# A routed block: the table of each slot's token as sums of fp32 products on the chip

## What was changed

VectorE makes two 128x128 fp32 matrices for each tile of tokens: `place_hot` has a 1 where a token's slot lies within its chunk of 128 slots, and `chunk_token` the token's number less 2048 in the column of its chunk. TensorE multiplies the two and adds up over the 16 tiles in PSUM, so that the sum plus 2048 is the token of each slot, or 2048 where there is none. VectorE then copies one column of the table per expert tile to the list that gather and scatter use. The products are done in the draining steps. The DRAM table, its clearing, its scatters and the loads from it are gone; the clearing of the gather buffers stands in the setup.

```diff
-    table_dram = nc.dram_tensor("token_of_slot", ...)
+    CHUNKS = E * BIN // P
+    ROUND = 1.5 * (1 << 23)
 # SyncE
-            for p in range(2):
-                sp.wait_ge(scattered[p], NT // 2 * 16)
...
-                    row = sp.value_load(plan[0:1, 1, bass.ds(j.n, 1)], ...)
-                    sp.dma_start(idx[j.of(RING)][:], table_dram[bass.ds(row, P), :]).then_inc(idx_in[j.of(RING)], 16)
 # GpSimd, setup_rest
-                then(pool.memset(no_token[:], TOKENS))
-                pool.dma_start(table_dram..., no_token[:]).then_inc(table_clear, 16)
+                nc.gpsimd.iota(chunk_int[:], pattern=[[1, CHUNKS]], base=int(ROUND), ...)
+                nc.gpsimd.iota(place_int[:], pattern=[[1, P]], base=0, ...)
+                pool.memset(slot_offset[:], -63.5).then_inc(slot_offset_ready, 1)
+                for i in range(RING):
+                    pool.memset(tok[i][:], 0.0).then_inc(tok_clear, 1)
 # GpSimd, attention
-                t = step.tile(-6)
-                if t:
-                    if 2 <= t.n < NT - 2:
-                        pool.wait_ge(scattered[t.of(2)], t.turn(2) * 16)
-                    nc.gpsimd.tensor_copy(token[own(t.n)][:], token_ids[:, bass.ds(t.n, 1)])...
-                    pool.wait_ge(slot_ready, t.n + 1)
-                    nc.gpsimd.indirect_dma_start(table_dram, ...slot..., token...)
             attention_steps.run(attention)
-            for i in range(RING):
-                pool.memset(tok[i][:], 0.0).then_inc(tok_clear, 1)
             pool.wait_ge(tok_clear, RING)
+            for p in range(2):
+                pool.wait_ge(x2n_stored[p], NT // 2 * 16)
+            pool.wait_ge(x2_stored, NT * 16)
 # VectorE, attention
+                if tr:
+                    dve.wait_ge(slot_summed, tr.n + 1)
+                    nc.vector.tensor_scalar(chunk_up[:], slot_f[:], 1.0 / P, ROUND, ALU.mult, ALU.add).then_inc(chunk_found, 1)
...
+                if tr:
+                    dve.wait_ge(chunk_found, tr.n + 1)
+                    nc.vector.tensor_scalar(chunk_rows[:], chunk_up[:], ROUND, float(P), ALU.subtract, ALU.mult).then_inc(rows_found, 1)
...
                 if tr:
-                    dve.wait_ge(slot_summed, tr.n + 1)
-                    if 2 <= tr.n < NT - 2:
-                        dve.wait_ge(scattered[tr.of(2)], tr.turn(2) * 16)
-                    nc.vector.tensor_copy(slot[own(tr.n)][:], slot_f[:]).then_inc(slot_ready, 1)
+                    dve.wait_ge(rows_found, tr.n + 1)
+                    nc.vector.tensor_scalar(place_hot[:, tr.n, :], place_row[:], chunk_rows[:, 0:1], slot_f[:, 0:1],
+                                            ALU.add, ALU.is_equal).then_inc(place_ready, 1)
+                    nc.vector.tensor_scalar(chunk_token[:, tr.n, :], chunk_row[:], chunk_up[:, 0:1], token_under[:, tr.n:tr.n + 1],
+                                            ALU.is_equal, ALU.mult).then_inc(index_ready, 1)
 # VectorE, behind attention
+            dve.wait_ge(table_done, NT)
+            nc.vector.tensor_scalar(slot_token[:, 0:CHUNKS], ps_S[:, 512:512 + CHUNKS], float(TOKENS), None, ALU.add).then_inc(table_read, 1)
...
+            def find_idx(j):
+                chunk = dve.value_load(plan[0:1, 1, j.n:j.n + 1], ...)
+                nc.vector.tensor_copy(idx[:, j.n:j.n + 1], slot_token[:, bass.ds(chunk, 1)]).then_inc(idx_ready, 1)
 # VectorE, experts
                     dve.wait_ge(gathered[j.of(RING)], (j.turn(RING) + 1) * 16)
-                    nc.vector.tensor_copy(out_idx[j.of(RING)][:], idx[j.of(RING)][:]).then_inc(idx_kept, 1)
+                if step.tile(GATHER_AHEAD):
+                    find_idx(step.tile(GATHER_AHEAD))
...
             dve.wait_ge(plan_ready, 1)
+            dve.wait_ge(table_read, 1)
+            for n in range(GATHER_AHEAD - 1):
+                find_idx(Tile(n))
 # TensorE
+        TABLE_TILES = {NT + 1: range(0, 6), NT + 2: range(6, 12), NT + 3: range(12, 14), NT + 4: range(14, 15), NT + 5: range(15, NT)}
+            def list_tokens(tiles):
+                for n in tiles:
+                    ...
+                    nc.tensor.matmul(ps_S[:, 512:512 + CHUNKS], place_hot[:, n, :], chunk_token[:, n, :], start=n == 0, stop=n == NT - 1, ...)
                     nc.tensor.matmul(ps_T[:, RANK:RANK + E], before_bf[:], onehot[:], start=True, stop=False)
-                    nc.tensor.matmul(ps_T[:, RANK:RANK + E], ones_bf[:], seen[:], start=False, stop=True).then_inc(rank_done, 1)
+                    nc.tensor.matmul(ps_T[:, RANK:RANK + E], ones_bf[:], seen[:], start=False, stop=False)
+                    nc.tensor.matmul(ps_T[:, RANK:RANK + E], ones_bf[0:1, :], slot_offset[:], start=False, stop=True).then_inc(rank_done, 1)
+                if step.base in TABLE_TILES:
+                    list_tokens(TABLE_TILES[step.base])
```

More of the change, by code:

```diff
@@ L97, in flamingo_block @@
     rows_dram = nc.dram_tensor("token_rows", (TOKENS, ROW), F32, kind="Internal").ap()
-    table_dram = nc.dram_tensor("token_of_slot", (E * BIN + (NM - NT) * P, 1), U32, kind="Internal").ap()
     b2_dram = nc.dram_tensor("b2_parts", (3, E * D), BF16, kind="Internal").ap()
@@ L127, in flamingo_block @@
         token_ids = sb("token_ids", [P, NT], I32)
-        no_token = sb("no_token", [P, E * BIN // P + NM - NT], U32)
+        chunk_int, chunk_row = sb("chunk_int", [P, CHUNKS], I32), sb("chunk_row", [P, CHUNKS])
+        place_int, place_row = sb("place_int", [P, P], I32), sb("place_row", [P, P])
+        token_under = sb("token_under", [P, NT])
+        slot_offset = sb("slot_offset", [1, E], BF16)
         wq_sb, wk_sb, wv_sb, wo_sb = (sb(f"w{n}_sb", [P, D]) for n in "qkvo")
@@ L188, in flamingo_block @@
         slot_f = sb("slot_f", [P, 1])
-        slot = [sb(f"slot{i}", [P, 1], U32) for i in range(4)]
-        token = [sb(f"token{i}", [P, 1], U32) for i in range(4)]
+        chunk_up, chunk_rows = sb("chunk_up", [P, 1]), sb("chunk_rows", [P, 1])
+        place_hot = sb("place_hot", [P, NT, P])
+        chunk_token = sb("chunk_token", [P, NT, CHUNKS])
+        slot_token = sb("slot_token", [P, CHUNKS + NM - NT], U32)
         half_down = sb("half_down", [1, E])
@@ L198, in flamingo_block @@
         iota_j = sb("iota_j", [1, NM])
-        iota_row = sb("iota_row", [1, NM])
         past = sb("past", [1, NM, E])
@@ L204, in flamingo_block @@
         plan = sb("plan", [1, 2, NM], I32)
-        idx = [sb(f"idx{i}", [P, 1], U32) for i in range(RING)]
-        out_idx = [sb(f"out_idx{i}", [P, 1], U32) for i in range(RING)]
+        idx = sb("idx", [P, NM], U32)
         tok = [sb(f"tok{i}", [P, ROW]) for i in range(RING)]
@@ L227, in flamingo_block @@
         ld_c = [sem(f"ld_c{i}") for i in range(2)]
-        table_clear, bias_out, bias_in = sem("table_clear"), sem("bias_out"), sem("bias_in")
+        bias_out, bias_in = sem("bias_out"), sem("bias_in")
         pool_step, consts, v_clear, ident_ready = sem("pool_step"), sem("consts"), sem("v_clear"), sem("ident_ready")
@@ L245, in flamingo_block @@
             sem(n) for n in ("logits_done", "top_done", "logits_read", "neg_top_done", "gate_summed", "score_done", "scale_done"))
-        onehot_done, rank_done, slot_summed, slot_ready, seen_done, token_ready = (
-            sem(n) for n in ("onehot_done", "rank_done", "slot_summed", "slot_ready", "seen_done", "token_ready"))
+        onehot_done, rank_done, slot_summed, chunk_found, rows_found, place_ready, index_ready, table_done, seen_done = (
+            sem(n) for n in ("onehot_done", "rank_done", "slot_summed", "chunk_found", "rows_found", "place_ready", "index_ready",
+                             "table_done", "seen_done"))
         x2n_stored = [sem(f"x2n_stored{i}") for i in range(2)]
         x2_stored = sem("x2_stored")
-        scattered = [sem(f"scattered{i}") for i in range(2)]
-        half_down_ready, rows_planned = sem("half_down_ready"), sem("rows_planned")
+        half_down_ready, table_read, idx_ready, slot_offset_ready = (
+            sem(n) for n in ("half_down_ready", "table_read", "idx_ready", "slot_offset_ready"))
         count_done, plan_ready = sem("count_done"), sem("plan_ready")
-        idx_kept = sem("idx_kept")
-        idx_in = [sem(f"idx_in{i}") for i in range(RING)]
         gathered = [sem(f"gathered{i}") for i in range(RING)]
@@ L266, in flamingo_block @@
         expert_steps = Steps(NM, ahead=1, behind=1)
-        expert_loads = Steps(NM, ahead=0, behind=0)
         expert_scatters = Steps(NM, ahead=GATHER_AHEAD, behind=0)
@@ L276, in flamingo_block @@
         ps_Y = [ps_PT[:, 0:D], ps_PT[:, 512:512 + D]]
-        def own(n):
-            return n % 2 + (2 if n >= NT - 2 else 0)
         def v_tile(t):
@@ L348, in _ @@
             attention_steps.run(attention)
-            for p in range(2):
-                sp.wait_ge(scattered[p], NT // 2 * 16)
[L353 to L362, removed]
-                    sp.dma_start(idx[j.of(RING)][:], table_dram[bass.ds(row, P), :]).then_inc(idx_in[j.of(RING)], 16)
```

(67 more changed lines are left out.)

## The program it belongs to

```python
x = x + tanh(g_xattn) * attention(layernorm(x), context, mask)   # 16 heads of 8
h = layernorm(x)
gates = softmax((h @ w_red) @ normalised(wg).T, axis=1)
idx = argmax(gates, axis=1)                                      # the token's expert
y = gelu(h @ w1[idx] + b1[idx]) @ w2[idx] + b2[idx]              # 128 -> 512 -> 128
x = x + tanh(g_ffn) * y * gates[idx]
```

## Baseline

| what | value |
|---|---|
| time, median of 3 runs | 229.27 us (228.06 to 230.61) |
| profiled execution: own time, span | 228.89 us, 227.2 us |
| busy: PE, DVE, ACT, POOL | 175.7, 130.8, 103.8, 125.3 us |
| gathers, L492 (POOL) | 23, 1031 ns each |
| scatters to the table, L473 (POOL) | 16, 1035 ns each |
| scatters to the output, L485 (POOL) | 23, 1031 ns each |
| 22 to 124 us of the span: PE, DVE busy | 94.60, 87.16 us |
| 136 to 158 us of the span: PE, DVE busy | 5.76, 6.62 us |

### Its profile

The page is one execution under the profiler, slowest core; times in us unless marked ns, Lnnn a source line. Parts: engine busy times, 40 slices in busy tenths (PEclk is TensorE's granted clock), DMA queues, the critical chain, the costliest instruction groups (busy, mean ns, idle before and its releaser), DMA issues.

```text
span 227.2 us, 5018 instructions
## 1 busy us (share of the span) xinstructions
PE 175.7 (77%) x1430; PEld 140.8 (62%) x1430; DVE 130.8 (58%) x541; ACT 103.8 (46%) x329; POOL 125.3 (55%) x214
## 2 busy tenths in 40 slices
PE   0886999999996999999988630260599999999760
PEld 0652567788764778767767420350499999878650
DVE  2526387888996999999888834700124343423210
ACT  2332356677663677666545213000155565554420
POOL 5537633555277455676643543601757777777760
PEclk9999999999999999999999855587589999999997
DMA  3161022222035333433327110000322221220000
GB/s 102 33 171 50 4 59 61 62 70 72 23 78 66 82 55 71 61 77 70 71 23 122 47 37 16 12 0 0 89 69 59 63 63 44 72 56 22 27 19 0
DMA packets 18771, 12.37 MB, mean 54 GB/s; under 512 B 7180, under 2 KB 15889, under 8 KB 18744
## 3 DMA queue, kind: packets, MB, share of 16 engines
q1 hardware_dynamic: 15928, 8.58, 17.9%
q0 software_dynamic: 2384, 3.27, 5.4%
q10 hardware_dynamic: 432, 0.20, 0.3%
HBM read 9.70 MB, written 3.72 MB: 59 GB/s over the span
## 4 chain that ended last, share of the span: by engine, by line
PE 41%; DVE 17%; issue 13%; DMA 12%; POOL 5%; another core or an unknown queue 1%; ACT 1%; POOLq 1%; SPq 0%; DVEq 0%
PE ps_O L976 9%; DMA token_of_slot<-token,slot 9%; PE ps_PT L1086 5%; PE ps_S L931 5%; PE ps_T L1067 4%; DVE under_max L739 4%; DVE row_max L733 4%; POOL out_dram L485 3%; PE ps_QKV L1067 3%; PE ps_PT L940 3%; DMA tok<-token_rows,idx 3%; DVE o_sb L704 2%; PE ps_M L992 2%; PE ps_T L996 2%; DVE recip L686 1%
## 5 line engine op out<-in xcount | busy, mean ns | idle before, releaser
L976 PE MATMUL ps_O<-v_st,probsT 128*128 128x108 f32 x256 | 37.1, 279 | 0.7 <-ACT probsT L517 0.7
L517 ACT COPY probsT<-ps_PT 128x512 f32<-128x512 f32 x32 | 18.6, 586 | 35.0 <-PE ps_PT L940 35.0
L976 PEld LDWEIGHTS ps_O<-v_st,probsT 128*128 128x128 f32 x256 | 32.6, 193 | 2.3 <-ACT probsT L517 1.7
L492 POOL DMA_INDIRECT tok<-token_rows,idx x23 | 23.7, 1031 | 18.5 <-DMA idx<-token_of_slot 12.4
L473 POOL DMA_INDIRECT token_of_slot<-token,slot x16 | 16.6, 1035 | 28.7 <-issue 24.8
L485 POOL DMA_INDIRECT out_dram<-res,out_idx x23 | 23.7, 1031 | 9.9 <-issue 6.1
L587 ACT COPY tokT<-ps_S 128x128 f32<-128x128 f32 x23 | 6.1, 265 | 44.6 <-PE ps_S L1075 44.6
L1086 PE MATMUL ps_PT<-w_sb,hidT 128*128 x184 | 25.1, 279 | 1.0 <-issue 0.8
L931 PE MATMUL ps_S<-k_st,qT 32*64 32x256 f32 x256 | 23.0, 432 | 3.1 <-remote 1.8
L733 DVE TENSOR_REDUCE row_max<-ps_S 128x8 f32<-128x512 f32 x32 | 20.6, 686 | 7.1 <-PE ps_S L931 6.7
L1086 PEld LDWEIGHTS ps_PT<-w_sb,hidT 128*128 128x128 f32 x184 | 22.4, 191 | 2.3 <-issue 2.0
(11 more groups left out here) (154 smaller groups left out, 368.8 us busy)
## 6 DMA issues: line engine op xcount, KB each, us to landing
w_sb<-in_w_b_dram SPq DMA_DIRECT2D x8, 258.0 KB, 3.0
w_sb<-in_w_dram SPq DMA_DIRECT2D x8, 256.0 KB, 3.4
token_rows<-x_all SPq DMA_DIRECT2D x16, 66.0 KB, 3.6
cT<-in_ctx_T_dram SPq DMA_DIRECT2D x16, 64.0 KB, 2.1
token_rows<-x2n SPq DMA_DIRECT2D x16, 64.0 KB, 4.7
x_all<-in_x_dram SPq DMA_DIRECT2D x1, 768.0 KB, 5.2
idx<-token_of_slot SPq DMA_DIRECT2D x23, 0.5 KB, 2.0
tok<-token_rows,idx POOLq DMA_INDIRECT x23, 2.9
```

The lines of the kernel that those rows point to most:

```text
L492: nc.gpsimd.indirect_dma_start(tok[j.of(RING)][:], None, rows_dram, bass.IndirectOffsetOnAxis(ap=idx[j.of(RING)][:, 0:1], axis=0), bounds_ ...
L517: nc.scalar.copy(probsT[:, cols], ps_PT[:, cols]).then_inc(PT_read, 1)
L976: ins = nc.tensor.matmul(ps_O[:, r * VW:(r + REPEATS) * VW], probsT[:, r * P:r * P + P], v_st[:, tp.n, r * VW:r * VW + VW].unsqueeze(1).to ...
```

## On the chip

Run time went down by 5.8%.

The changed kernel takes 215.84 us (median of 4 runs, 214.1 to 217.1) against 228.86 us before it (median of 4): a ratio of 0.9416, 95% interval 0.9315 to 0.9518, so 13 us less. The four runs are two pairs, 217.0 and 217.1 us at a mean granted TensorE clock of 0.946 of full speed, and 214.1 and 214.7 us at 0.970 and 0.965, and the profile is of the first pair. The profiled execution took 217.03 us with a span of 215.3 us; PE was busy 185.0 us, DVE 140.8, ACT 103.9, POOL 105.4.

A forecast was written before the change was run, and what follows sets the result against it. Bounds: VectorE in attention steps, waits for DRAM scatters in the drain and up to the first expert result, GpSimd in the expert stage. 229.3 - 16.7 + 6 = 218.5 us, put at 217.5, range 211.5 to 224.

The forecast's parts named there:

- 229.3 - 16.7 + 6: Whole kernel: time before, less the gain up to the first result scatter with the drain, plus added work; 218.5 us, put at 217.5.
- The last scatter's latency: Last slot sum to first result scatter: the 10.91 us landing and DRAM path go, 27.6 us becomes 16.4, 11 us less.
- The drain: Steps behind the last full one: scatter wait removed, about 3.7 us, 2 more guessed for one tile earlier; added work about 1.5.
- The attention steps: Ten full steps: about 0.65 us more VectorE work per tile, 0.29 of it slack, so 0.35 us each, 3.5 us.
- Index loads and warming: Before the experts: six index loads at about 0.8 us each, 5 us; 5.25 us of warming products hide beside them.
- The rival in which a second register load makes VectorE the bound of the expert stage: Expert tile 3.2 instead of 2.65 us, 12 us over 22 tiles; about 234 us in all; slower by over 1%: 0.04.
- The clearing of the gather buffers: Moves into the first attention step and costs perhaps 1 us there.
- The end: First result scatter to the end of the kernel: the forecast's sum has no term for it.

## Looking back

### Why the prediction was right, and which of its steps failed

The forecast was 217.5 us (211.5 to 224); measured were 215.84. The size held for the stretch in which most is gained, though not the reason given for it, and the total was close partly because misses cancelled, which is luck: the drain (from the last score shift to the last slot sum) gave 3.5 us less than forecast, the steps with the clearing of the gather buffers cost 2.1 less, and the end, taken as unchanged, was 2.6 shorter. The forecast's own sum, 229.3 - 16.7 + 6, gives 218.6 us; no row stands behind the 1 us taken off it.

**The main cause.** The gain comes from the 16 scatters of 128 entries of 4 bytes to DRAM being gone. They land one behind the other, some 4 to 5 us apart (in the kernel before the tenth landed at 127.1 us and the sixteenth at 153.7, 4.4 us each), and the completions of other DMAs come late with them: the last store of rows, which the gathers need, landed 13.06 us after its issue in a kernel with scatters that no load waited for, and 2.67 us after it in the same kernel without them. Left out alone, with the loads of indices kept (from a table that the setup makes), the scatters are worth 9.7% (a ratio of 0.9031 to the kernel before). Of the 20.6 us between the spans of the two kernels with the 13.06 and the 2.67 us, 13.0 lie between the last slot sum and the first result scatter and 6.1 in the drain, where VectorE had waited for earlier scatters. Put back into the changed kernel with nobody reading the table, they cost 3.6% (a ratio of 0.9753 instead of 0.9416), and the stretch from the last slot sum to the first result scatter is 27.1 us again instead of 16.7. The table on the chip and all that makes it give back the rest: the changed kernel's span is 6.4 us longer than that of the kernel without scatters (215.3 and 208.9 us), 3.5 of it up to the last score shift and 3.6 in the drain, although the kernel without scatters lost some 1.9 us of its own drain to the clearing of the gather buffers, which the change had moved to the setup.

The Trainium skill (DMA: Bandwidth & Descriptors, Queues, rings and completion order) says that a DMA's semaphore increment lands only after every earlier write from that DMA engine, whatever queue it came from. The trace agrees: 13.06 against 2.67 us for one store, while the profile has no packet on the engines from 148 to 157 us. Scatters of 128 rows of 512 B to the output land 2.3 us after issue at one every 2.65 us, those of 4 B 8.9 us in the drain. The Trainium skill (DMA: Bandwidth & Descriptors, Specifications) says that transfers under 512 B are done as read-modify-write. That would fit, but no run here shows it; whether it is the size of an entry or the nearness of the addresses wasn't tried.

**The last scatter's latency (right in size, wrong in kind).** The prediction said that the 10.91 us from the last scatter's issue to its landing fall away and that the first result scatter then comes 16.4 us behind the last slot sum instead of 27.6. It came 16.7 us behind it, and the terms of that sum held one by one (table and plan 3.0 us where 3 was said, six index copies 4.9 where 5 was). But the 10.91 us are no latency of one scatter. With the loads freed from waiting for it, the kernel before took as long as ever (ratio 1.0032), since the row stores were held up in the same place.

**The drain (the step that failed).** The prediction counted 3.7 us for VectorE's wait for an earlier scatter and 2 for another, less 1.5 for added work: 4.2 us gained. The drain of the profiled execution shrank by 0.7 us, from 20.6 to 19.9. The waits were sized right: taken out of the kernel before, with a buffer for every tile, they shorten the drain to 15.3 us, by 5.3 (the time stayed nearly the same there, ratio 0.9935, because the scatters still landed late). The term that failed is the added work, 19.9 - 15.3 = 4.6 us instead of 1.5. The products were priced for the last tile alone. The other 15 stand in TensorE's queue in the drain, ahead of the transpose and the logits of the next step:

```profile
132.19 2.93 PE L908 MATMUL ps_S<-chunk_token,place_hot 128*128 128x128 f32 x12
...
136.37 2.93 PE L908 MATMUL ps_S<-chunk_token,place_hot 128*128 128x128 f32 x12
...
136.48 0.17 DVE L729 CUSTOM_DVE_ANT_0 slot_prod<-ps_T,onehot 128x8 f32<-128x8 f32 x1 [1.24 <-PE ps_T L1041]
```

These are six products each, in the changed kernel's timeline, at the lower clock level, 1.2 GHz (granted 0.78 as a mean from 124 to 136 us and 0.50 from 136 to 150). VectorE then waits 1.24 and 2.56 us for the next rank. In the kernel with the scatters put back the clock stayed at 1.00 until 136 us; six products took 1.60 us there:

```profile
131.02 1.60 PE L919 MATMUL ps_S<-chunk_token,place_hot 128*128 128x128 f32 x12
```

Its drain took 16.5 us, and 16.8 in the changed kernel with an addition of VectorE moved, whose clock stayed up as well: 1.2 to 1.5 us above 15.3, about what the prediction had put. So the added work was priced as at the full clock, and the drain is where the clock falls. That is read from one execution of each kernel, and what the products cost by themselves was not settled: issuing six of them twice gave a ratio of 0.9488, with an interval that overlaps the change's.

**The attention steps (right in size).** Predicted were 0.35 us more for each of ten full steps, 3.5 us. A step grew from 6.53 to 6.92 us, 0.39. To the last score shift that is 2.4 us and not 3.9, since the kernel before had one step that was 1.4 us longer: TensorE stood 1.76 us between two halves of the scores, for something that the profile doesn't name, and the kernel without scatters has no such step. The slack went as said; the added work is 0.25 us each for the two matrices, and, not foreseen, the bf16 addition to the counts takes 0.43 instead of 0.15 us, as GpSimd without its scatters spreads the keys at the same time. Moving that addition did not free it (ratio 0.9363 against 0.9416, intervals that overlap); with the scatters put back it takes 0.15 us and a step 6.70.

**Index loads and warming (right).** The first index came 1.0 us behind the plan, the following ones every 0.74 us (0.8 were said). The warming products, 5.49 us, end as the first tile's rows and weights arrive. The rival in which a second register load makes VectorE the bound of the expert stage did not come: results leave about every 2.7 us, as before, at GpSimd's pace. (Its price was also added up low: 12 us more in that stage and 0.65 us in all 16 steps make about 237 us from the forecast's sum, not 234.)

**The clearing of the gather buffers** was priced at 1 us in the first step; `under_max` starts at 20.9 us instead of 20.8. **The end** was taken as unchanged and is 2.6 us shorter: 1.2 up to the last result scatter, where TensorE had waited 3.7 us for the last gather, and 1.4 behind it. That was only read from two executions.

### What to carry to other kernels

Before pricing a wait for a DMA, look at all DMAs of the stretch: when plain stores land late and the engines are idle, look for a stream of tiny scattered writes. Here it held the completions, and neither freeing one reader nor adding buffers helped. Test by leaving the small writes out, before anything is built in their place. Work that is moved to an idle engine has to be priced at the clock which that engine has in that stretch, and by what stands behind it in the queue.

### What the runs showed of the hardware

- A scatter of 128 entries of 4 bytes costs some 4 to 5 us of completion time in series (six landings in 26.6 us in the kernel before; 4.5 us by the estimate with a buffer for every tile), unseen in the DMA's busy share (0.06 in 136 to 150 us of the kernel before).
- The same code gets different clocks: in 124 to 136 and 136 to 150 us the changed kernel was granted 0.78 and 0.50 in the profiled execution, the one with the addition moved 1.00 and 0.66; its drain took 16.8 us instead of 19.9. TensorE's work ahead of the fall doesn't tell them apart: from 126 to 130 us it was busy 2.69 us in the first, whose clock then fell to 0.50 by 132 us, and 2.70 in the second, whose clock stayed at 1.00 until 140.
- Some VectorE operations are held while GpSimd works. Before the change the last plan operation took 2.24 us, beside GpSimd's clearing of the gather buffers; with the clearing in the setup, 0.17. The Trainium skill (SBUF — State Buffer, SBUF: two separate sides) calls the port pair that the two share an exclusive lock for a whole instruction. The trace agrees that one blocks the other, 2.24 against 0.17 us; but the operation was held through all eight clears and not through one (it ended at 145.90 us, the last clear at 145.87).

Timeline of the kernel before, 134 to 161 us:

```profile
143.66 2.24 DVE L825 TENSOR_SCALAR plan<-plan_e 1x23 int32<-1x23 f32 x1
143.75 2.12 POOL L478 MEMSET tok<- 128x260 f32 x8
```
